# A fused attention, windowed attention and MLP kernel: the first attention's steps in another order, its inputs loaded in another order, and the first projections of the window stage in four banks

### What is the reference?

```python
x = x + attn(layernorm(x))               # 16 heads of 8, causal, rotary
x = x + ffn(layernorm(x))                # DEPTH = 2 layers

def attn(x):
    q, k, v = split(x @ W_qkv.T)         # q, k rotated by position
    scores = q @ k.T / sqrt(8)           # causal mask
    return softmax(scores) @ v @ W_out.T

def layer(x):                            # inside ffn
    h = shift_token(x)
    q, k, v = split(h @ wqkv)
    q = l2norm(q) * q_scale
    k = l2norm(k) * k_scale
    q, k = rotary_xpos(q, k)
    x = x + local_attention(q, k, v) @ wo     # window 64, looks one window back
    h = layernorm(shift_token(x)) * g + b
    a, gate = split(h @ w1 + b1)
    return x + (a * gelu(gate)) @ w2 + b2
```

### What was edited?

Three things are changed; the arithmetic stays.

1. In the first attention several pieces move to other steps. On TensorE the transposition of x goes from step 2 to 1, the swapped projection from 7 to 4, behind the transposition of the maxima, the plain projection from 4 to 6, the second placing of the maxima from 9 to 11, the weightings 2 and 3 of p-2 from steps 5 and 10 to 6 and 8. The other engines' lists follow: among them VectorE aligns the second denominators at step 9 in place of 11 and normalises them at 11, and splits the statistics of p-3 into two parts at 8 and 14; ScalarE copies the transposed x at step 1.
2. The first x tile is loaded first, then the constants in another order on semaphores of their own, and each engine waits for them only where it needs them. VectorE's cast of the selection matrix moves to the start of period -1.
3. In the window stage the four units of sequence 0 go to banks 0 to 3 and don't wait for one another, and the weights of v are split into high and low parts apart from, and partly after, those of q and k.

```diff
--- before.py
+++ after.py
@@ -100,17 +100,15 @@
         sp.dma_start(dst, t["b_" + name][at]).then_inc(w["sems"]["w_in"], 16)
 
 
-def high_weights(nc, w):
-
-    for name in ("w_qk", "w_v"):
-        nc.scalar.activation(w[name + "_hi"][:], w[name], ACT.Copy).then_inc(w["sems"]["w_hi"], 1)
-
-
-def low_weights(nc, w):
-
-    for name in ("w_qk", "w_v"):
-        nc.vector.tensor_tensor(w[name + "_lo"][:], w[name], w[name + "_hi"][:].bitcast(F32),
-                                ALU.subtract).then_inc(w["sems"]["w_lo"], 1)
+def high_weights(nc, w, name):
+
+    nc.scalar.activation(w[name + "_hi"][:], w[name], ACT.Copy).then_inc(w["sems"]["w_hi"], 1)
+
+
+def low_weights(nc, w, name):
+
+    nc.vector.tensor_tensor(w[name + "_lo"][:], w[name], w[name + "_hi"][:].bitcast(F32),
+                            ALU.subtract).then_inc(w["sems"]["w_lo"], 1)
 
 
 def scaled_tables(nc, w, side):
@@ -182,6 +180,7 @@
         partsT = bank_m[:, 0:T // 2].bitcast(BF16)
 
         const_in = sem("const_in")
+        shifts_in, w_qk_in, rope_in, sel_in = sem("shifts_in"), sem("w_qk_in"), sem("rope_in"), sem("sel_in")
         x_in = [sem("x_in0"), sem("x_in1")]
         const_set = sem("const_set")
         sel_set = sem("sel_set")
@@ -230,7 +229,7 @@
 
         block = ctx.enter_context(nc.Block())
         x_tiles = t["L0_attn_x"].rearrange("n (t p) d -> n p t d", p=128)
-        N_CONST = 11
+        N_CONST = 6
         LAG = 6
 
         def e_head(p, k):
@@ -260,15 +259,17 @@
 
         @block.sync
         def _(sp):
-            for name, dst in (("shifts", m["shifts"][:]), ("identb", identb[:])):
-                sp.dma_start(dst, t[name]).then_inc(const_in, 16)
-            for name, dst in (("w_qk", w_qk[:]), ("w_v", w_v[:]), ("w_out", w_out[:]), ("rope_c", rope_c[:]),
-                              ("rope_s", rope_s[:]), ("mask_q", mask_q[:]), ("max_rows", max_rows[:]), ("k_ones", k_ones[:]),
-                              ("sel", sel_raw[:])):
+            sp.dma_start(xa[:, rows(0), :], x_tiles[0]).then_inc(x_in[0], 16)
+            sp.dma_start(m["shifts"][:], t["shifts"]).then_inc(shifts_in, 16)
+            sp.dma_start(w_qk[:], t["a_w_qk"]).then_inc(w_qk_in, 16)
+            for name, dst in (("rope_c", rope_c[:]), ("rope_s", rope_s[:])):
+                sp.dma_start(dst, t["a_" + name]).then_inc(rope_in, 16)
+            sp.dma_start(sel_raw[:], t["a_sel"]).then_inc(sel_in, 16)
+            sp.dma_start(xa[:, rows(1), :], x_tiles[1]).then_inc(x_in[1], 16)
+            sp.dma_start(identb[:], t["identb"]).then_inc(const_in, 16)
+            for name, dst in (("k_ones", k_ones[:]), ("mask_q", mask_q[:]), ("w_v", w_v[:]), ("max_rows", max_rows[:]),
+                              ("w_out", w_out[:])):
                 sp.dma_start(dst, t["a_" + name]).then_inc(const_in, 16)
-
-            for s in range(2):
-                sp.dma_start(xa[:, rows(s), :], x_tiles[s]).then_inc(x_in[s], 16)
             load_weights(sp, t, window, 0)
             for name in ("rope", "head_sum", "mask_q", "mask_k", "head_row"):
                 sp.dma_start(window[name][:], t["b_" + name]).then_inc(window["sems"]["const_in"], 16)
@@ -345,9 +346,7 @@
 
         @block.tensor
         def _(pe):
-            pe.wait_ge(const_in, 16 * N_CONST)
-            pe.wait_ge(const_set, 11)
-            pe.wait_ge(sel_set, 1)
+            pe.wait_ge(shifts_in, 16)
 
             def transpose_x(s):
                 pe.wait_ge(xn_set, count(s, 1))
@@ -360,7 +359,6 @@
                 last.then_inc(xT_mm, 1)
 
             def project_qk(s, par):
-                pe.wait_ge(xT_set, count(s, 1))
                 if live(s - 1):
                     pe.wait_ge(slots_set, 2 * count(s - 1, 4, 2))
                 for i in range(2):
@@ -368,7 +366,7 @@
                 last.then_inc(qk_mm, 1)
 
             def project_swapped(s, par):
-
+                pe.wait_ge(xT_set, count(s, 1))
                 for i in range(2):
                     last = nc.tensor.matmul(bank_7[:, i * T:(i + 1) * T], w_qk[:, 2 + i, :], xT[par][:], start=True, stop=True)
                 last.then_inc(swap_mm, 1)
@@ -514,34 +512,49 @@
                                             w_out[:, e, :], start=(e == 0), stop=(e == 1))
                 last.then_inc(out_mm, 1)
 
+            def wait_constants(k):
+                if k == 0:
+                    pe.wait_ge(w_qk_in, 16)
+                if k == 12:
+                    pe.wait_ge(sel_set, 1)
+                    pe.wait_ge(const_in, 16 * N_CONST)
+                    pe.wait_ge(const_set, 11)
+
             def period(p, par):
                 for k in range(16):
+                    if isinstance(p, int) and p == -1:
+                        wait_constants(k)
                     if k % 2 == 0:
                         scores(p, k, par)
-                    if k == 4 and live(p - 1):
-                        transpose_max(p - 1)
+                    if k == 6 and live(p - 2):
+                        weigh(p - 2, 2, par)
+                    if k == 6 and live(p + 1):
+                        project_qk(p + 1, 1 - par)
+                    if k == 8 and live(p - 2):
+                        weigh(p - 2, 3, par)
                     if live(p):
                         if k in (0, 2, 8):
                             spread(p, {0: 1, 2: 2, 8: 3}[k])
                         if k == 11:
                             project_v(p, par)
+                    if k == 0 and live(p - 2):
+                        weigh(p - 2, 1, par)
+                    if live(p + 1):
+                        if k == 1:
+                            transpose_x(p + 1)
+                    if k == 4:
+                        if live(p - 1):
+                            transpose_max(p - 1)
+                        if live(p + 1):
+                            project_swapped(p + 1, 1 - par)
                     if live(p - 1):
-                        if k in (5, 9):
-                            place_max(p - 1, k // 9, 1 - par)
+                        if k in (5, 11):
+                            place_max(p - 1, k // 11, 1 - par)
                         if k == 13:
                             weigh(p - 1, 0, 1 - par)
-                    if live(p - 2):
-                        if k in (0, 5, 10):
-                            weigh(p - 2, {0: 1, 5: 2, 10: 3}[k], par)
-                        if k in (14, 15):
-                            project_out(p - 2, k - 14)
+                    if live(p - 2) and k in (14, 15):
+                        project_out(p - 2, k - 14)
                     if live(p + 1):
-                        if k == 2:
-                            transpose_x(p + 1)
-                        if k == 4:
-                            project_qk(p + 1, 1 - par)
-                        if k == 7:
-                            project_swapped(p + 1, 1 - par)
                         if k == 12:
                             spread(p + 1, 0)
 
@@ -549,16 +562,15 @@
 
         @block.vector
         def _(dve):
-            dve.wait_ge(const_in, 16 * N_CONST)
-            nc.vector.tensor_copy(sel[:].rearrange("p a b c n -> p (a b c n)"), sel_raw[:]).then_inc(sel_set, 1)
-
-            def norm_stats(s, st, mv, st_sem, mv_sem, done):
+            def norm_sums(s, st, st_sem, mv_sem):
 
                 if live(s - 1):
                     dve.wait_ge(mv_sem, count(s - 1, 2, 1))
                 dve.sem_inc(dve_held, 1)
                 for i in range(TILES):
                     nc.vector.bn_stats(st[:, i, :], tile(xa, s, i)).then_inc(st_sem, 1)
+
+            def norm_moments(s, st, mv, st_sem, mv_sem, done):
                 if live(s - 1):
                     dve.wait_ge(done, count(s - 1, 1))
                 for i in range(TILES):
@@ -618,6 +630,11 @@
                 if e == 0 and live(s - 1):
                     dve.wait_ge(out_mm, count(s - 1, 2, 1))
                 nc.vector.tensor_tensor(oT[:, e, :], bank_o[:, 0:T], inv_den[:], ALU.mult).then_inc(oT_set, 1)
+
+            def set_constants():
+                dve.wait_ge(rope_in, 32)
+                dve.wait_ge(sel_in, 16)
+                nc.vector.tensor_copy(sel[:].rearrange("p a b c n -> p (a b c n)"), sel_raw[:]).then_inc(sel_set, 1)
 
             def next_weights(k):
                 if k == 0:
@@ -631,51 +648,57 @@
 
             def period(p, par):
                 for k in range(16):
+                    if isinstance(p, int) and p == -1 and k == 0:
+                        set_constants()
                     if isinstance(p, int) and p == 0:
                         next_weights(k)
-                    if k == 12 and live(p - 2):
-                        normalize(p - 2, 1)
                     if k % 2 == 0 and live(p):
                         row_max(p, k, par)
-                    if k == 10 and live(p - 3):
-                        dve.wait_ge(xa_set, count(p - 3, 1))
-                        norm_stats(p - 3, stats2, mean_var2, stats2_set, mv2_set, z_set)
```

(116 more changed lines are left out.)

### Where does the old version spend its time?

How to read it: one execution, slowest core, us unless ns; L and a number is a source line. 1 busy time by engine, 2 the same in 40 slices (tenths; PEclk the granted TensorE clock), 3 DMA queues, 4 the chain that set the end, 5 groups by cost and what they waited for, 6 DMA issues and landing times. The chain is left out here.

```text
span 2316.5 us, 79410 instructions
## 1 busy us (share of the span) xinstructions
PE 2114.6 (91%) x28692; PEld 1617.4 (70%) x28692; DVE 1606.0 (69%) x3862; ACT 1189.8 (51%) x2449; POOL 941.3 (41%) x1551
## 2 busy tenths in 40 slices
PE   5988888888875999999999979959999999999799
PEld 3555555555544777777777769937777777777698
DVE  3677777777744777777777758747777777777576
ACT  1566666666642444444444448624444444444486
POOL 1455555555533333333333305533333333333055
PEclk7899999999976999999999989969999999999899
DMA  4000000000001111111111101111111111111011
GB/s 145 2 1 0 0 0 0 0 0 0 0 1 30 30 28 27 27 27 27 27 27 27 25 24 34 36 33 30 28 27 27 27 27 27 27 27 28 20 34 38
DMA packets 68463, 54.96 MB, mean 24 GB/s; under 512 B 7520, under 2 KB 66320, under 8 KB 68240
## 3 DMA queue, kind: packets, MB, share of 16 engines
q1 hardware_dynamic: 68368, 53.69, 9.3%
HBM read 11.73 MB, written 8.39 MB: 9 GB/s over the span
## 5 line engine op out<-in xcount | busy, mean ns | idle before, releaser
L822 POOL TENSOR_TENSOR b_unit_all<-b_rot_c,b_rot_s 128x256 f32<-128x256 f32 x512 | 387.0, 776 | 793.4 <-DVE b_rot_s L1092 485.8
L1204 ACT ACTIVATE b_sq_all<-bank 128x512 f32<-128x512 f32 x256 | 152.9, 597 | 378.0 <-PE bank L874 378.0
L573 DVE TENSOR_REDUCE a_row_max<-quad 128x2 f32<-128x256 f32 (+1 forms) x512 | 261.2, 552 | 106.7 <-PE quad L429 103.4
L1091 DVE TENSOR_TENSOR b_rot_c<-bank,b_tab_c 128x512 f32<-128x512 f32 x256 | 176.7, 690 | 195.4 <-ACT b_sq_all L1204 190.7
L295 POOL TENSOR_SCALAR_AFFINE_SELECT a_probs<-a_probs 128x256 f32<-128x256 f32 x512 | 195.8, 406 | 267.5 <-ACT a_probs L702 265.9
L702 ACT ACTIVATE a_probs<-quad 128x768 f32<-128x768 f32 x256 | 207.4, 810 | 173.7 <-PE quad L441 152.3
L1055 DVE TENSOR_REDUCE b_row_max<-quad 128x4 f32<-128x512 f32 (+1 forms) x256 | 198.9, 819 | 112.7 <-PE quad L923 112.7
L1185 ACT ACTIVATE b_probs<-quad 128x1280 f32<-128x1280 f32 x128 | 158.2, 1236 | 108.5 <-PE quad L953 108.5
L872 PE MATMUL bank<-b_hT_hi,b_w_qk_hi 128*128 128x256 f32 x512 | 174.4, 341 | 38.2 <-DVE b_rot_s L1092 25.6
L1092 DVE TENSOR_TENSOR b_rot_s<-bank,b_tab_s 128x512 f32<-128x512 f32 x256 | 174.4, 681 | 0.0
L1108 DVE TENSOR_TENSOR b_heads<-b_unit_all,b_rep 128x512 f32<-128x512 f32 x256 | 164.4, 684 | 0.0
(11 more groups left out here) (181 smaller groups left out, 5701.2 us busy)
## 6 DMA issues: line engine op xcount, KB each, us to landing
b_rep<-b_rn SPq DMA_DIRECT2D x256, 128.0 KB, 2.6
out<-c_res SPq DMA_DIRECT2D x64, 128.0 KB, 1.8
xa<-L_attn_x_dram SPq DMA_DIRECT2D x32, 128.0 KB, 2.1
b_sq_all<-b_w_qk_dram SPq DMA_DIRECT2D x3, 512.0 KB, 3.5
a_sel_raw<-a_sel_dram SPq DMA_DIRECT2D x1, 1024.0 KB, 6.1
b_sq_all<-b_w_v_dram SPq DMA_DIRECT2D x3, 256.0 KB, 3.8
b_w_o<-b_w_o_dram SPq DMA_DIRECT2D x3, 256.0 KB, 3.7
c_w<-c_w_dram SPq DMA_DIRECT2D x2, 342.0 KB, 3.2
```

Source lines behind the costliest of these rows:

```text
L573: nc.vector.tensor_reduce(row_maxs[par][:, i, h:h + 2], pair_s[:, :, cols], AX.X, ALU.max).then_inc(max_set, 1)
L822: nc.gpsimd.tensor_tensor(g["unit"][u][:, half, :], g["rot_c"][u % 2][:, half, :], g["rot_s"][u % 2][:, 1 - half, :], ALU.add).then_inc(s_ ...
L1091: nc.vector.tensor_tensor(g["rot_c"][u % 2][:], src, g["tab_c"][:, u % 2], ALU.mult).then_inc(s_["rot"], 1)
L1204: nc.scalar.activation(g["sq"][u], bank_6[:].rearrange("p (a t) -> p a t", a=2), ACT.Square).then_inc(s_["squares"], 1)
```

### How long did it take before?

| | |
|---|---|
| time, median of 3 | 2319.32 us (2311.63 to 2319.67) |
| profiled execution | 2318.14 us, span 2316.5 us |
| mean granted TensorE clock | 0.954 |
| busy: TensorE, its weight loads | 2114.6 us (91%), 1617.4 us |
| busy: VectorE, ScalarE, GpSimd | 1606.0, 1189.8, 941.3 us |
| 200 to 600 us, first attention: busy TensorE / VectorE / ScalarE, in the part from 400 to 500 us | 87.84 / 76.32 / 63.71 us of 100 |
| window stage from 800 to 1000 us: busy TensorE / VectorE / ScalarE | 198.94 / 146.06 / 92.43 us of 200 |
| granted clock: 0 to 60, 60 to 90, 90 to 120, 400 to 500 us | 0.69, 0.70, 1.00, 1.00 |

### Did it help?

Change in run time: -1.3%.

The changed kernel took 2287.24 us (median of 4, 2285.29 to 2291.3), the kernel before 2319.49 us in the runs beside it: a ratio of 0.9869, 95% interval 0.9847 to 0.9891, or 32 us less. Its profiled execution spans 2283.7 us against 2316.5.

The account below looks back on a forecast made before the run. The prediction took TensorE as the fullest engine in the first attention, losing short waits. It summed 38 + 7 + 12 = 57 us off 2319 to 2262, leaned to 2265 us, range 2240 to 2292 with 8 chances in 10.

Parts of the forecast that it names:

- The window stage: Window stage, sequence 0: four banks remove three rotation waits, 6.3 us; 6 us counted for each of two layers, 12 us.
- The start: Kernel start: with x first its statistics begin early, but the first rotation stays behind the selection matrix's cast; 7 us.
- The first attention: First attention: two TensorE waits, 1.39 us a period, vanish; 1.2 us net over 32 sequences, 38 us.
- the 0.19 us left for denser lists: First attention, each period: 1.39 us of waits vanish, but only 1.2 us net was counted as gain.
- VectorE's tight place: First attention, step 5: two wide VectorE pieces; the wait for row maxima, 0.86 us a period, stays or grows.
- its rival: First attention, steps 4 to 11: later projections hold VectorE, periods grow 0.8 us, about 2326 us; slower by over 0.5%: 0.03.

### Why was the prediction right in direction and too large?

The kernel became 32 us faster (2319.5 to 2287.2 us), where 57 us were summed and 54 predicted; the time lies near the upper end of the range 2240 to 2292. It lies inside because the range was wide, not because the working held: the largest term of the sum was four times too big. Three separate gains make the 32 us up: 13.7 us in the two window and MLP stages, nearly all from the four banks, 8 to 10 us from the new step order in the first attention, where 38 were counted, and 7.3 us at the start. In the traces 4.2 us more come from how long TensorE stood at half clock early in the first attention; no run ties that to a part of the change.

**The window stage: right.** The prediction took three waits of 2.1 us for rotations out of each layer, 12 us in all. From the first transposition of z, where the window stage begins, to the end the changed kernel takes 1601.3 us against 1615.1. With all four units in one bank again, and nothing else changed, this stretch took 1614.4 us (and the kernel 2302.7), so the four banks carry 13.1 of the 13.7 us and nothing is paid back later.

**The start: right.** Predicted 7 us, since the first rotation stays behind the cast of the selection matrix. The cast moved only from 11.67 to 11.26 us and the rotation stands right behind it, at 12.40 instead of 19.30; the first transposition of the maxima came 7.3 us earlier. With the old loads and waits at the start put back alone it came 8.8 us later, and the kernel took 2302.9 us.

**The first attention: the wrong term.** The prediction took 1.39 us of waits out of each period, left 0.19 for the lists that get denser, and counted 1.2 us over 32 sequences, 38 us. The waits did go: the stand before the weighting (1.07 us a period) and the one before the projection (0.32 us). But a regular period fell only from 19.64 to 19.05 us on average, 0.59 us. With the old step order put back alone the kernel took 2296.9 us, so the order is worth 9.6 us, a quarter of the 38. The failed step is the 0.19 us left for denser lists: the prediction subtracted named waits of one engine from a period in which four in-order engines hand work around, and took 1.2 of the 1.39 us as gain, where 0.80 us came back each period. Over 32 sequences 0.59 us make 19, half of the 38. It also counted nothing for falls of the clock, which cost 7 more. The runs show where this went:

- *New stands.* In the rows from 200 to 600 us two waits of TensorE before transposed scores are new, 5.4 and 5.0 us, together 0.52 of the 0.80 us a period; the waits for row maxima stayed (17.2, now 17.6 us), as the prediction had allowed for. ScalarE's list at step 9 now holds the slots, the high part and the inverted denominators, 1.9 us in a row, ahead of the exponential of step 10. TensorE's transposed scores of step 12 wait for it: they start 0.60 us after the first scores, where in steps without a wait they start with them. With only the inversion put behind that exponential, step 12 shrank from 2.76 to 2.38 us, the period from 19.05 to 18.80, and the kernel took 2272.7 us. The other new stand, 0.6 us from first to transposed scores in step 6 for the added maxima, can mostly be moved only: with the third weighting put back ahead of the scores of step 6 it went, but the waits for row maxima grew to 21.4 us over the same 400, a period still took 18.9 us and the kernel 2286.8.
- *Falls of the clock.* In the changed kernel five of 29 periods held a stretch of 3.4 us at 1.2 GHz and took about 1.45 us longer, 7 us in all. The old order had none, in either of its two traces. They begin behind steps 10 to 12, in which TensorE now stands several times (2.96 us busy in 3.5), and with two products there merely repeated the falls went, the period stayed 19.05 us and the kernel took 2282.7 us, 4.5 us less for more work. What is not shown is that little work by itself brings the clock down: TensorE is busy for the same 2.96 us at this place in the next period, which has no fall, and for only 2.44 us in 3.5 around the stand of 1.06 us before a weighting in the kernel before, with the clock at 1.00. The Trainium skill's page "TensorE: Matmul & The Clock Gate", section "A second HAM failure mode: psum-queue depth-cycling", tells of a bf16 kernel in which micro-idles between groups of matmuls, frequent enough, make the clock go down and up. The falls here, between stands of only 0.3 to 0.6 us, look like it, and filling two of the stands ended them; but the old order had longer stands and no falls, so the idles alone don't explain them.

That step 5 would be VectorE's tight place, as the prediction had it, is there (TensorE waits for the maxima added in step 5), but its rival, a period longer by 0.8 us, did not come: the period became 0.59 us shorter. What stays open is why a fall comes in some periods and not in their neighbours, where the remaining 0.3 of the 0.80 us a period went, and what sets the period at 18.8 us once the stand of step 12 is gone.

### What carries over to other kernels?

In a loop of in-order engines, a wait that you take out is worth what the next wait leaves of it: after moving pieces, walk each engine's list step by step and ask what now stands ahead of the piece that the fullest engine needs next; here that was about 0.8 us of denominators ahead of one exponential. In this case gains at the edges, where one chain runs alone, could be summed from the rows (12 us counted, 13.7 measured; 7 and 7.3); of the 1.39 us of waits taken out inside the full loop, 0.59 came off the period, so such a sum wants every step of every engine before it is trusted. And look at the granted clock of the steady stretch after a reorder: a list that is denser on average can still bring falls that the old one didn't have, and a few repeated matmuls in a stand that exists anyway may be cheaper than the fall.

### What was not expected of the hardware?

- With TensorE busy for 91.6% of the stretch from 220 to 600 us (348.02 of 380) the granted clock still fell to 1.2 GHz for 3.4 us at a time, each fall costing about 1.45 us; with the old order it was busy 88.0% (334.55 of 380) and the clock never fell there. Neither the mean load nor TensorE's busy share just before tells whether it falls: 2.96 us of 3.5 before a fall, the same 2.96 one period later without one, and 2.44 in the kernel before without one.
- The number of long periods differs between kernels whose first attention has the same steady code: five, nine with one bank in the window stage, seven with the old start. The times may spread with it: 2292.5 to 2315.1 us with one bank, where the mean granted clock was 0.966 in the fastest execution and 0.941 in the slowest, but 2271.7 to 2274.3 us for the kernel with the inversion moved, whose trace has no long period in the steady part. Only one execution of each kernel was traced, so this is not shown.
- The period after the first transposition of the maxima took 20.5 to 26.5 us in eight traces, depending on where the first stretch at half clock ended (at 55 us in the trace with 20.5, at 83 in the one with 26.5): several microseconds of difference between two single profiles can be that alone.
